# Score normalisation of a window attention: square root and reciprocal of 16 columns between two VectorE block transposes instead of 512 columns

## The diff under test

The variances in bank 7 are transposed in 32x32 blocks on VectorE into `stdT`. In each block of 32 rows all rows of the bank are alike, so after the transpose all 32 columns of a block are alike, and one column in 32 is kept: ScalarE takes the square root of these 16 columns (`std16`, 128x16), VectorE their reciprocal, and a second block transpose, which reads each of the 16 columns 32 times, writes `rsc` (128x512) as it was. The signal that frees bank 7 for the variances of the next group is now that of the first transpose.

```diff
@@ variances(cg), TensorE
                     if cg >= 1:
-                        pe.wait_ge(std_rdy, cg)
+                        pe.wait_ge(var_turned, cg)
@@ std(cg), ScalarE
-                act.wait_ge(var_rdy, cg + 1)
+                act.wait_ge(var_turned, cg + 1)
                 if cg >= 2:
-                    act.wait_ge(o_read, cg - 1)
-                act.activation(rsc[cg % 2], bank(7), ACT.Sqrt, bias=mask[:, 7:8]).then_inc(std_rdy, 1)
+                    act.wait_ge(scale_rdy, cg - 1)
+                act.activation(std16[cg % 2], stdT[cg % 2].rearrange("p (n r) -> p n r", r=32)[:, :, 0],
+                               ACT.Sqrt, bias=mask[:, 7:8]).then_inc(std_rdy, 1)
@@ the loop over the groups, VectorE
                 for cg in range(8):
+                    dve.wait_ge(var_rdy, cg + 1)
+                    if cg >= 2:
+                        dve.wait_ge(std_rdy, cg - 1)
+                    dve.transpose(stdT[cg % 2], bank(7)).then_inc(var_turned, 1)
                     dve.wait_ge(std_rdy, cg + 1)
-                    dve.reciprocal(rsc[cg % 2], rsc[cg % 2]).then_inc(scale_rdy, 1)
+                    dve.reciprocal(std16[cg % 2], std16[cg % 2]).then_inc(std_inv, 1)
+                    dve.wait_ge(std_inv, cg + 1)
+                    if cg >= 2:
+                        dve.wait_ge(o_read, cg - 1)
+                    dve.transpose(rsc[cg % 2].rearrange("p (n r) -> p n r", r=32),
+                                  std16[cg % 2].unsqueeze(2).broadcast_to([P, 16, 32])).then_inc(scale_rdy, 1)
                     if cg in (0, 1):
                         centre_keys(1, 2 + cg)
```

More of the change, by code:

```diff
@@ L96, in build @@
         rsc = [at((32 + 2 * n) * K, BANK) for n in range(2)]
+        stdT = [at((76 + 2 * n) * K, BANK) for n in range(2)]
+        std16 = [at(80 * K + 64 * n, 16) for n in range(2)]
         WP = sb("WP", [P, 1280], F16)
@@ L218, in build @@
         k_summed, k_centred = sem("keys_summed"), sem("keys_centred")
+        var_turned, std_inv = sem("variances_turned"), sem("deviations_inverted")
         bfin_added, proj_rdy, x_rdy = sem("bfin_added"), sem("proj_ready"), sem("x_ready")
```

## The computation

```python
score = score + jnp.einsum('bhid,ohid->bohi', k_m, pat_m)
mean = jnp.mean(score, axis=-1, keepdims=True)
std = jnp.sqrt(jnp.var(score, axis=-1, ddof=1, keepdims=True) + EPS)   # EPS = 1e-5
score = (score - mean) / std
out = jnp.einsum('bohi,bhid->bohd', score, v)    # b: 32 windows, h: 8 heads, d: 32
...
return out @ W_fin + b_fin
```

## Baseline

| | before |
|---|---|
| time, median of 3 runs | 413.59 us (413.45 to 413.71) |
| time of the profiled execution | 413.45 us |
| its span | 411.5 us |
| TensorE matmuls, busy | 296.9 us (72%) |
| VectorE, busy | 281.6 us (68%) |
| ScalarE, busy | 218.8 us (53%) |
| GpSimd, busy | 171.6 us (42%) |
| reciprocals of the score stage (L1258) | 26.8 us, 8 of 3345 ns |
| VectorE idle ahead of them | 4.7 us, released by the square root (L948) |

### Its profile

One profiled execution on the slowest core, in us unless ns is written; L12 is line 12 of the kernel. 1 busy time (PEld: TensorE's weight loads), 2 busy tenths in 40 slices (PEclk: granted clock), 3 DMA queues, 4 the chain that ended last, 5 costly groups with the idle time before them and its releaser, 6 DMA issues.

```text
span 411.5 us, 13362 instructions
## 1 busy us (share of the span) xinstructions
PE 296.9 (72%) x5349; PEld 202.4 (49%) x5349; DVE 281.6 (68%) x590; ACT 218.8 (53%) x426; POOL 171.6 (42%) x128
## 2 busy tenths in 40 slices
PE   0388979998945589973456870407599999999970
PEld 0345656554544122210455850304488878787850
DVE  3774894599985745577742129694298989898973
ACT  3645716657723658762652244500177777777750
POOL 5300074068320345659900032000547777777640
PEclk9999979999975559999557987555599999999995
DMA  4103666541008399900000430200101111111104
GB/s 151 48 4 74 143 201 137 139 142 58 5 2 280 110 355 417 390 7 2 0 2 3 163 129 0 102 0 0 33 29 41 41 37 41 40 41 40 35 18 156
DMA packets 31178, 37.20 MB, mean 90 GB/s; under 512 B 20964, under 2 KB 23524, under 8 KB 29716
## 3 DMA queue, kind: packets, MB, share of 16 engines
q1 hardware_dynamic: 28628, 32.55, 24.0%
q0 software_dynamic: 2496, 3.84, 3.0%
HBM read 29.33 MB, written 7.14 MB: 89 GB/s over the span
## 4 chain that ended last, share of the span: by engine, by line
PE 36%; DVE 11%; issue 4%; ACT 2%; DMA 2%; SPq 1%; POOL 0%; POOLq 0%; DVEq 0%; ACTq 0%
PE ps L840 16%; PE ps L851 5%; PE ps L747 2%; PE ps L804 2%; PE ps L760 2%; PE ps L852 2%; DVE arena L1187 1%; PE ps L780 1%; ACT arena L1008 1%; DVE arena L1168 1%; PE ps L820 1%; PE ps L438 1%; PE ps L731 1%; PE ps L722 1%; DVE arena L1450 1%
## 5 line engine op out<-in xcount | busy, mean ns | idle before, releaser
L840 PE MATMUL ps<-arena 128*128 128x128 f16 x936 | 75.6, 227 | 2.2 <-issue 2.0
L1044 ACT ACTIVATE arena<-ps 128x384 f32<-128x384 f32 x78 | 38.2, 490 | 55.0 <-PE ps L840 52.7
L840 PEld LDWEIGHTS ps<-arena 128*128 x936 | 55.1, 99 | 13.0 <-issue 4.7
L1133 POOL DMA_INDIRECT arena<-rows_x,arena x39 | 38.3, 981 | 52.9 <-DVE arena L1465 40.7
L1502 DVE TENSOR_TENSOR arena<-ps,arena 128x384 f32<-128x384 f32 x78 | 43.4, 556 | 11.4 <-ACT arena L1044 9.5
L1145 POOL DMA_INDIRECT parts<-arena x39 | 39.8, 1021 | 20.6 <-DVE arena L1491 12.4
L1092 POOL TENSOR_TENSOR arena<-arena 128x1024 f32<-128x1024 f32 x8 | 23.4, 2943 | 57.0 <-DVE arena L1242 39.9
L1487 DVE TENSOR_TENSOR arena<-arena 128x384 f16<-128x384 f32 x78 | 42.8, 549 | 0.1
L1113 POOL TENSOR_TENSOR arena<-arena 64x768 f16<-64x768 f32 x16 | 26.2, 1640 | 39.7 <-ACT arena L976 39.7
L1030 ACT CAST arena<-arena 128x384 f16<-128x384 f32 x78 | 39.2, 503 | 0.2 <-DVE arena L1502 0.2
L851 PE MATMUL ps<-arena 128*128 x234 | 38.3, 227 | 1.0 <-DVE arena L1487 0.8
(11 more groups left out here) (207 smaller groups left out, 628.7 us busy)
## 6 DMA issues: line engine op xcount, KB each, us to landing
arena<-in_wc SPq DMA_DIRECT2D x8, 1024.0 KB, 7.2
arena<-in_w SPq DMA_DIRECT2D x16, 384.0 KB, 5.1
c_dram<-arena SPq DMA_DIRECT2D x32, 128.0 KB, 2.8
arena<-c_dram SPq DMA_DIRECT2D x16, 256.0 KB, 4.0
arena<-in_w SPq DMA_DIRECT2D x1, 1536.0 KB, 6.2
arena<-in_numbers SPq DMA_DIRECT2D x1, 1024.0 KB, 8.3
rows_x<-arena SPq DMA_DIRECT2D x1, 1024.0 KB, 3.8
arena<-parts SPq DMA_DIRECT2D x8, 128.0 KB, 2.3
```

Source lines behind the costliest of these rows:

```text
L840: mm = pe.matmul(bank(2 * w + half)[:, c * P:(c + 1) * P], wt.rearrange("p a n -> p (a n)"), xb[b % 2][:, i * P:(i + 1) * P], start=(i == ...
L1044: act.activation(s32[half], bank(half)[:, 0:HALF], ACT.Silu).then_inc(s_rdy, 1)
L1133: pool.indirect_dma_start(xg[b % 4], None, rows_x, bass.IndirectOffsetOnAxis(ap=row_i[:, b:b + 1], axis=0)).then_inc(gathered[b % 4], 16)
```

## Forecast, written ahead of the run

The score stage was taken as bounded by VectorE, with TensorE close behind (26.45 and 24.87 of 27 us busy). Gains of 2.1 + 0.6 + 1.8 = 4.5 us gave 409.0 us, range 407.4 to 411.2.

## Measured

Faster: a run takes 0.71% less time than it did.

The change made the kernel faster: 410.49 us against 413.65 us (medians of 16 runs each, side by side), a ratio of 0.9929 with a 95% interval of 0.9908 to 0.9949, which is 2.9 us less (2.1 to 3.8). The single runs spread widely: 408.08 to 413.55 us with the change, 412.12 to 415.69 us before. The forecast was 409.0 us.

The account below looks back on a forecast made before the run.

Parts of the forecast that it names:

- The end of the stage: From the last variances to the product, nothing overlapping: 4.24 us falls to about 2.4, saving 1.8 us in full.
- A transpose of 128x512 f32: Two added per group on VectorE, each priced at 0.69 us like a product of the same elements.
- the small root and reciprocal: Operations on 16 columns in each group, priced at 0.20 us each by ScalarE's time for 128x16.
- The handoffs: Four in the chain from last variances to product, 0.1 to 0.2 us each.
- The strongest way to be slower: Block transpose takes 2 us; VectorE needs some 5.3 against 4.15 per group, ending near 420 us; slower overall: chance 0.05.
- Mid-stage: In the score stage only TensorE's idle time comes back: 2.1 us in a 27 us window, some 0.6 us before it.

Follow-up runs that it names:

- second comparison: The changed kernel, unedited, measured once more against the kernel before, on the same chip as the kernel with two groups: 409.67 us against 413.51 us, ratio 0.9896.

## Review

### Why the prediction was right in direction, and which of its terms was wrong

**The main cause.** The kernel became faster because the chain that ends the score stage (transposes, root and reciprocal of the last group, between its variances and its product) got 2.1 us shorter: 2.14 us instead of 4.24, in a place where nothing overlaps it. With only the last two of eight groups changed, the kernel already took 411.02 us against 413.51 (ratio 0.9942, 0.9916 to 0.9969), with the same short chain. With the first seven groups changed and the last one not, it took 413.37 us against 413.86 (0.9983, 0.9955 to 1.0012), so that no gain can be told from none. The chain is thus most of the gain; whether it is all of it is not shown, since the full change, measured beside the kernel with two groups, took 409.67 us, 1.35 us less.

**The end of the stage was priced well.** The forecast let this chain fall from 4.24 to about 2.4 us, a gain of 1.8, and it is 2.1. A transpose of 128x512 f32, which stood in no trace before, was priced at 0.69 us by the product of the same elements, and took 0.70 to 0.72; the small root and reciprocal took 0.32 and 0.25 us where 0.20 each was put in. The handoffs, put at 0.1 to 0.2 us each, were 0.03 to 0.04, which made up for that. The strongest way to be slower, a transpose of 2 us that would have made VectorE the slower engine, did not come about. What the forecast did not say is that the chain also needs VectorE free in time: with the last group alone changed, the first transpose followed directly on the old reciprocal and product of the group before. From the start of the last variance matmuls to the last product it then took 4.14 us, where it took 5.37 before and 3.26 with the full change, and the kernel took 413.26 us against 413.86 (ratio 0.996 to 1.002).

**Mid-stage was the wrong term.** The forecast took TensorE's idle time in a window of 27 us, 2.1 us, and some 0.6 us ahead of it, as time that would come back when VectorE was relieved, 2.7 us in all. Nothing came back: from the first score matmul to the last variances it took 33.55 us before, and 33.80 and 33.38 us in two traces after, although VectorE was busy for 21.69 us in the stage instead of 30.97. The step that failed is to read idle time of the next engine as time lost to the first. TensorE's waits have two sources here. The one that ended with ScalarE, and behind it with VectorE, was 1.53 us before and 0.74 us after. But TensorE also waits for its own program, which by the trace comes in pieces of 16,384 bytes: all 19 waits of over 0.15 us that the eight traces put down to no engine in the stage end 0.42 to 0.70 us after such a piece has landed. When TensorE reaches such a border earlier, it waits there longer. At the border of two pieces that lies in the fifth group's scores the wait was too short to be listed before, 0.77 us after the change, 1.69 us with two key centrings of VectorE moved ahead of the stage, and 2.23 us with root, reciprocal and transposes left out altogether. Every kernel passed this border 0.53 to 0.64 us after its piece landed, and the piece landed 17.9 to 18.9 us after the first score matmul whether VectorE was busy for 30.97 us of the stage or for 8.40. So by these traces the 1.53 us had cost next to nothing: TensorE came out of that wait about in time for the piece. The kernel without root, reciprocal and transposes took 36.18 us for the stretch that takes 33.55 before, about 1.4 us of them by a lower granted clock; taking all of this work off VectorE did not shorten the stretch. What decides when a piece is sent for is not shown.

**The number had luck.** Of the 4.5 us that the forecast added up, 1.8 were well founded. Without the mid-stage term it would have been 413.59 - 1.8 = 411.8 us, outside its own range of 407.4 to 411.2, and with the measured 2.1 us it is 411.5. The 410.49 us lie inside because the time fell by some 0.8 us more than the chain, and no term of the forecast stands for that.

**A wait that the change moved.** One key centring on VectorE, 0.69 us elsewhere, took 2.91 us after the change, since it now began just behind an addition of GpSimd (timeline of the changed kernel, both engines):

```profile
82.17 2.87 POOL L1097 TENSOR_TENSOR arena<-arena 128x1024 f32<-128x1024 f32 x1 [17.00 <-DMA arena<-c_dram]
...
82.68 2.91 DVE L1229 SCALAR_TENSOR_TENSOR arena<-kmean,arena 128x512 f32<-128x512 f32 x1
```

GpSimd ended at 85.04 us and VectorE 0.55 us later, as if it had hardly begun until then. In the kernel before, the other key centring met the next addition late in its run, took 1.43 us and also ended 0.55 us behind it. After the change the delay made TensorE wait 0.74 us for ScalarE's squares of the scores. Moved ahead of the stage, the centring took 0.69 us and that wait was gone, but the stretch still took 34.20 us: the time was lost again at the next border of the program. So removing this delay did not bring the forecast gain.

**What stays open.** By the traces the whole stage, up to the last matmul of the projection, became 2.2 us shorter in the first trace of the change and 2.9 us in the second; the measured times fell by 2.9 us (2.1 to 3.8) and, by the ratio of the second comparison, by 4.3 us (3.1 to 5.5; its medians lie 3.8 us apart). The rest is not accounted for. The part behind the projection, whose code is the same everywhere, took between 287.9 and 292.0 us in eight traces, and the part ahead of the stage between 76.5 and 78.4, so one trace each cannot tell a gain of 1 us in either from chance. A part of the stage's own gain, 0.4 and 0.7 us, lies in the projection and is the clock's: from the end of the last product to the last matmul the mean granted clock was 0.57 of full speed before and 0.78 and 0.84 in the two traces of the change. TensorE stood still for 2.29 us ahead of the second half of the projection instead of 4.40. But with two groups changed it also stood still for 2.29 us, and the second half began at the lower clock (1.2 instead of 2.4 GHz), so that this share cannot be put down to the change.

### What to carry to other kernels

An operation that fills an engine mid-stage is worth most where the stage ends and nothing overlaps it; price that chain first, and check that the engine is free when the chain begins. Before idle time of the next engine is counted as a gain, look at what ended each of its waits: one that the profile lists as "issue", in the midst of like instructions and, wherever it shows, at the same instruction, can be a wait for the program itself, and then grows by what other waits lose. Where values are alike along a dimension, a block transpose on either side of a costly function can pay: 0.72 + 0.32 + 0.25 + 0.71 = 2.00 us of work here instead of 0.69 + 3.34 = 4.03 us.

### What the runs showed of the hardware

- A block transpose of 128x512 f32 on VectorE took 0.70 to 0.72 us from PSUM and 0.71 us from 16 SBUF columns each read 32 times, against 0.69 us for a product of as many elements; the repeated read cost nothing extra that shows.
- The reciprocal on VectorE took 3.34 us for 128x512 f32 and 0.25 us for 128x16, an estimated 6.2 ns for each further column by these two sizes.
- By the trace TensorE's program arrives in pieces of 16,384 bytes. In a stage of small matmuls TensorE went on 0.42 to 0.70 us after a piece had landed, and its wait for one was up to 2.23 us.
- A VectorE operation that reads two SBUF operands was held up by a GpSimd addition for about 2.2 us (2.91 instead of 0.69). The Trainium skill, page "SBUF — State Buffer", section "SBUF: two separate sides", says that such a pair shares a port as an exclusive lock, which the first to start holds for its whole instruction. The trace agrees: VectorE's operation ended 0.55 us after GpSimd's. It agrees the other way round too: an addition of GpSimd that began 0.07 us after such an operation took 3.37 us instead of 2.87.
